# Sixteen-head attention: outputs turned a step later, queries and maxima turned in late slots, fewer stirring products

## What was changed

The outputs of a step are turned two steps later in two halves, in slots 2 and 3 (before: one step later, in slot 7), and VectorE normalizes them in slot 4, between the slot's two maxima (before: behind slot 7). The queries are put into bank 7 in slot 6 and three of the four tiles of maxima turned in slot 7, the last in slot 0 (before: all in slot 0, behind two stirring products). The stirring in the slots with exponentials alone goes. The loop gets five more bodies.

```diff
--- before.py
+++ after.py
@@ -343,7 +343,7 @@
         STEP = 8
         EXP_AFTER = STEP + 2
         EXPS = STEP * STEPS
-        BODIES = EXPS + EXP_AFTER + 6
+        BODIES = EXPS + EXP_AFTER + 11
         ALL_FIVE = -(-2 * (EXPS - EXP_AFTER) // 3) * 3
 
         def exp_bank(m):
@@ -708,7 +708,7 @@
                 .then_inc(s_vaug, 1)
             for k in range(BODIES):
                 e, s, r = k - EXP_AFTER, k // STEP - 1, k % STEP
-                done = s - 1 if r == 4 and s >= 1 else None
+                done = s - 1 if r == 4 and 1 <= s <= STEPS else None
                 if 0 <= e < EXPS:
                     exps(e, done)
                 elif done is not None:
@@ -1061,9 +1061,10 @@
                     remainder(KINDS[2])
                 if k < EXPS:
                     maxima(2 * k)
+                if r == 4 and s >= 2:
+                    output(s - 2)
+                if k < EXPS:
                     maxima(2 * k + 1)
-                if r == 7 and s >= 1:
-                    output(s - 1)
             dve.wait_ge(s_att, G - 1)
             rows_ready(T)
             residual_norm(3, in_banks(1, 3), s_lout, 0, xb, o_rows, xc, y, s_var, s_rstd, s_rows)
@@ -1435,16 +1436,24 @@
                 pe.matmul(ps[:, 3 + n % 3, :], q_max[r, g, qt * P:(qt + 1) * P], kk[r, g, a, :],
                           start=True, stop=True).then_inc(s_aps, 1)
 
-            def turn_maxima(s):
-
-                g, a = divmod(s, 2)
-                stir(7, 2)
-                pe.matmul(ps[:, 7, :], ident_r[:, :], q_max[:, g, :], start=True, stop=False, skip_group_check=True)
-                pe.wait_ge(s_amax, 16 * (s + 1))
-                for qt in range(T):
-                    last = pe.matmul(ps[:, 7, qt * P:(qt + 1) * P], mx[:, a, qt, :], ident_r[:, :],
-                                     start=False, stop=True, skip_group_check=True)
-                last.then_inc(s_mps, 1)
+            def queries_put(s):
+
+                if s >= 3:
+                    pe.wait_ge(s_onrm, s - 2)
+                elif s >= 1:
+                    pe.wait_ge(s_shift, s)
+                else:
+                    pe.wait_ge(s_vaug, 1)
+                pe.matmul(ps[:, 7, :], ident_r[:, :], q_max[:, s // 2, :], start=True, stop=False,
+                          skip_group_check=True)
+
+            def turn_maxima(s, qt):
+
+                pe.wait_ge(s_amax, 16 * s + 4 * (qt + 1))
+                last = pe.matmul(ps[:, 7, qt * P:(qt + 1) * P], mx[:, s % 2, qt, :], ident_r[:, :],
+                                 start=False, stop=True, skip_group_check=True)
+                if qt == T - 1:
+                    last.then_inc(s_mps, 1)
 
             def scores_for_exps(m):
 
@@ -1475,12 +1484,17 @@
                                      skip_group_check=True)
                 last.then_inc(s_pv, 1)
 
-            def turn_output(s):
-
-                pe.wait_ge(s_oT, s + 1)
-                for t in range(T):
+            def turn_output(s, half):
+
+                if half == 0:
+                    pe.wait_ge(s_oT, s + 1)
+                    pe.wait_ge(s_shift, min(s + 3, STEPS))
+                    if s >= 1:
+                        pe.wait_ge(s_onrm, s)
+                for t in (2 * half, 2 * half + 1):
                     last = pe.transpose(ps[:, 7, t * P:(t + 1) * P], oT[:, t * P:(t + 1) * P], ident)
-                last.then_inc(s_ops, 1)
+                if half == 1:
+                    last.then_inc(s_ops, 1)
 
             def project_values():
 
@@ -1507,7 +1521,6 @@
             place_first(1)
             stir(7, 3)
 
-            free = (s_vaug, 1)
             for k in range(BODIES):
                 e, s, r = k - EXP_AFTER, k // STEP - 1, k % STEP
                 for i in range(2):
@@ -1521,18 +1534,17 @@
                     project_values()
                 if e < 3:
                     stir(6, 3)
-                if k > EXPS and e < EXPS:
-                    stir(5, 2)
                 if 3 <= e < EXPS + 3:
                     weigh((e - 3) // 2, (e - 3) % 2)
+                if r in (2, 3) and s >= 2:
+                    turn_output(s - 2, r - 2)
+                if r == 6 and s + 1 < STEPS:
+                    queries_put(s + 1)
+                if r == 7 and s + 1 < STEPS:
+                    for qt in range(T - 1):
+                        turn_maxima(s + 1, qt)
                 if r == 0 and 0 <= s < STEPS:
-                    pe.wait_ge(*free)
-                    turn_maxima(s)
-                    free = (s_shift, s + 1)
-                if r == 7 and s >= 1:
-                    pe.wait_ge(*free)
-                    turn_output(s - 1)
-                    free = (s_onrm, s)
+                    turn_maxima(s, T - 1)
             stir(2, 5)
             turn_rows(2, att)
             stir(2, 2)
```

## The program it belongs to

```python
q, k, v, kp = (_heads(x @ W.T, B, T) for W in (W_Q, W_K, W_V, W_K_prime))
attn   = softmax(einsum('bhqd,bhkd->bhqk', q, k)  / SCALE)
attn_p = softmax(einsum('bhqd,bhkd->bhqk', q, kp) / SCALE)
out_std = einsum('bhqk,bhkd->bhqd', attn, v)
out_p   = einsum('bhqk,bhkd->bhqd', attn_p, v)
out = alpha * out_std + (1.0 - alpha) * out_p
return out.transpose(0, 2, 1, 3).reshape(B, T, C) @ W_O.T
```

## Baseline

| what | value |
|---|---|
| time, median of 3 (lowest) | 340.63 us (340.28) |
| the profiled execution: its time, its span | 341.09 us, 339.6 us |
| cores' spans | 337.4 to 339.6 us, granted clock 0.987 to 0.995 |
| busy: TensorE, VectorE, ScalarE, GpSimd | 287.3, 227.5, 177.8, 97.4 us |
| 128 reductions of maxima, L1035 | 81.0 us busy, 685 ns each, 10.9 us idle before them, 9.6 of it until L1435 |
| 128 exponentials, L688 | 69.5 us busy, 597 ns each, 15.7 us idle before them, 14.0 of it until L1461 |
| 209 stirring products, L1290 (whole kernel) | 54.8 us busy |
| granted clock of TensorE, 82 to 200 us | 1.00 |
| from 118 to 130 us: TensorE, VectorE, ScalarE busy | 11.87, 10.70, 9.76 of 12.00 us |
| from 177 to 192 us: the same | 15.00, 1.93, 10.61 of 15.00 us |

### Its profile

How to read it: one execution, slowest core, us unless ns; L and a number is a source line. 1 busy time by engine, 2 the same in 40 slices (tenths; PEclk the granted TensorE clock), 3 DMA queues, 4 the chain that set the end, 5 groups by cost and what they waited for, 6 DMA issues and landing times.

```text
span 339.6 us, 6009 instructions; the slowest of 8 cores (337.4 to 339.6 us)
## 1 busy us (share of the span) xinstructions
PE 287.3 (85%) x2221; PEld 159.1 (47%) x2221; DVE 227.5 (67%) x623; ACT 177.8 (52%) x357; POOL 97.4 (29%) x101
## 2 busy tenths in 40 slices
PE   0599999999999999999999988768778776877872
PEld 0385645544444444444443343335557353555741
DVE  3751673365888988988890047988973697897363
ACT  1273032204238887887886713376584357658510
POOL 2442209420070000000000011668641066855110
PEclk9999999999999999999999999999999999999997
DMA  6997000000232000000000000001100010110001
GB/s 143 327 316 274 13 0 3 2 0 2 77 103 54 0 3 2 0 2 0 3 2 0 2 1 0 18 16 30 34 18 2 0 31 0 34 33 15 3 0 32
DMA packets 7085, 13.53 MB, mean 40 GB/s; under 512 B 1952, under 2 KB 3104, under 8 KB 6928
## 3 DMA queue, kind: packets, MB, share of 16 engines
q1 hardware_dynamic: 6624, 12.58, 12.9%
q10 hardware_dynamic: 432, 0.57, 0.6%
HBM read 9.08 MB, written 0.26 MB: 28 GB/s over the span
## 4 chain that ended last, share of the span: by engine, by line
PE 55%; DVE 16%; issue 7%; ACT 7%; DVEq 6%; POOL 3%; DMA 3%; ACTq 0%; POOLq 0%
PE ps L1473 11%; PE ps L1435 8%; PE ps L1290 8%; PE ps L1461 5%; DMA w<-wl 3%; ACT l_p L787 3%; PE ps L1378 2%; PE ps L1297 2%; PE ps L1393 2%; PE ps L1664 2%; DVE ssq L1128 2%; DVEq L1175 2%; DVEq L1129 2%; POOL rn L560 1%; DVE arena L1143 1%
## 5 line engine op out<-in xcount | busy, mean ns | idle before, releaser
L1035 DVE TENSOR_REDUCE mx<-ps 128x1 fp32r<-128x512 f32 x128 | 81.0, 685 | 10.9 <-PE ps L1435 9.6
L688 ACT ACTIVATE arena<-ps 128x512 f32<-128x512 f32 x128 | 69.5, 597 | 15.7 <-PE ps L1461 14.0
L1290 PE MATMUL ps<-calm 128*128 128x512 bf16 x209 | 54.8, 381 | 2.3 <-ACT kT L764 2.3
L1473 PE MATMUL ps<-arena,v_aug 128*32 128x256 f32 x512 | 40.3, 390 | 0.8
L560 POOL TENSOR_TENSOR rn<-ssq,small 128x8 f32<-128x8 f32 x16 | 27.6, 1724 | 21.1 <-DVE ssq L1131 21.1
L1435 PE MATMUL ps<-kk,q_max 32*128 32x512 f32 x128 | 33.0, 495 | 0.0
L1290 PEld LDWEIGHTS ps<-calm 128*128 128x128 bf16 x209 | 18.1, 99 | 29.0 <-issue 8.1
L787 ACT ACTIVATE l_p<-ps,l_nb,l_sc 128x128 f32<-128x128 f32 x64 | 24.1, 460 | 9.1 <-DVE l_nb L1176 9.0
L1566 PE MATMUL ps<-wqkv_sb,hT 128*128 128x512 f32 x48 | 24.7, 613 | 4.1 <-ACT hT L728 2.1
L1461 PE MATMUL ps<-q_exp,kk 32*128 32x512 f32 x128 | 27.6, 411 | 0.0
L522 POOL TENSOR_TENSOR ln_rs<-ln_ve,small 128x2 f32<-128x2 f32 (+1 forms) x10 | 8.2, 824 | 59.9 <-DVE ln_ve L865 32.1
(11 more groups left out here) (241 smaller groups left out, 511.3 us busy)
## 6 DMA issues: line engine op xcount, KB each, us to landing
arena<-x SPq DMA_DIRECT2D x4, 448.0 KB, 11.0
arena<-arena SPq DMA_DIRECT2D x14, 128.0 KB, 2.4
wqkv_sb<-wqkv SPq DMA_DIRECT2D x1, 1536.0 KB, 13.8
kk<-near SPq DMA_DIRECT2D x14, 64.0 KB, 2.1
fw_sb<-fw SPq DMA_DIRECT2D x1, 682.0 KB, 14.9
wa_sb<-ew_a SPq DMA_DIRECT2D x1, 640.0 KB, 8.3
wd_sb<-ew_d SPq DMA_DIRECT2D x1, 640.0 KB, 10.3
arena<-c_rot SPq DMA_DIRECT2D x1, 512.0 KB, 9.4
```

The lines of the kernel that those rows point to most:

```text
L688: act.activation(prob[:, w % 3, 2 * jp + i, :], ps[:, exp_bank(m), :], ACT.Exp, scale=HD ** -0.5).then_inc(s_exp, 1)
L1035: dve.tensor_reduce(mx[:, s % 2, qt, c:c + 1], ps[:, 3 + n % 3, :], AX.X, ALU.max, negate=True).then_inc(s_amax, 1)
L1290: pe.matmul(ps[:, bank, :], calm[:, 0:P], calm[:, :], start=True, stop=True)
L1473: last = pe.matmul(ps[32 * j:32 * j + 32, 6, half], v_aug[:, kt, 4 * (s // 2) + j, :], prob[:, w % 3, j, half], start=(kt == 0 and h == 0) ...
```

## Forecast, written ahead of the run

TensorE and VectorE were taken to share the limit, with ScalarE limiting the slots with exponentials alone once unstirred. Savings of 4.6 + 0.5 + 3.2 = 8.3 us, all on the path, gave 332.3 us, range 329.0 to 336.0.

## Measured

Run time went down by 0.53%.

| what | before | after |
|---|---|---|
| time, median of 13 runs | 340.86 us | 339.33 us |
| ratio after to before, 95% interval | | 0.9947 [0.9936, 0.9959] |
| profiled execution, slowest core's span | 339.6 us | 337.5 us |
| granted clock, by core | 0.987 to 0.995 | 0.981 to 0.991 |
| first to last reduction of maxima (start to start) | 93.9 to 94.0 us | 95.7 to 95.8 us |

The kernel is faster by 0.5%, where 2.5% were forecast. The attention's two stretches, the same within 0.2 us on all eight cores, moved in opposite ways: the stretch with maxima is 1.8 us longer, the late one 4.3 us shorter. In a few executions the cores of one die or of both run at a lower granted clock and the time is 15 to 30 us longer; the ratios, and the medians given with the experiments, leave these out.

What follows compares the result with a forecast made beforehand.

Steps and rivals of the forecast that it cites:

- VectorE's output: In each step's VectorE work: reciprocal and product of an output about 0.7 us, beside 10.4 for 16 maxima, together 11.1 us.
- late slots: Nine slots with exponentials alone: without stirring ScalarE limits at 1.09 us a slot, 10.6 us in place of 13.8, saving 3.2.
- The failed step: Steps of the attention: each falls from 12.0 to about 11.35 us, seven steps giving 4.6 us.
- the first border: Border outside the seven counted steps: claimed to give 0.5 us beside their 4.6 us.
- The pieces' price: TensorE's turned outputs, queries and turned maxima at each border: 0.59, about 0.23 and 0.39 us, 1.2 spread over five slots.
- The slack: Plain slots: TensorE needs about 1.25 us, under VectorE's 1.3; crowded borders exceed three score banks and VectorE runs dry.
- The border's stirring: At each of eight borders: removing the stirring takes out 0.54 us, all savings counted as on the path.
- The rival: Last slots without stirring: clock falls to 1.2 GHz, nine slots cost 18 us, 342 us total; no separate chance given.

## Afterwards

### Why the prediction was wrong

The kernel got 0.5% faster (340.86 to 339.33 us) where 2.5% were forecast. Below, the attention is the stretch from the first reduction of maxima to the last turned output, 113.7 us before and 111.2 after.

The main cause: the new order of TensorE's small pieces and of VectorE's output costs 4.4 us, and eats most of what the missing stirring gives. Without the stirring at the steps' borders and in the slots with exponentials alone, and with the old order, the attention takes 106.9 us; with the new order as well it takes 111.2 us, and the kernel ends at 339.33 us in place of 334.29. In each step TensorE's pieces became 0.50 us longer (1.91 in place of 1.41 us), and VectorE's output, moved between two maxima, holds TensorE up for 0.3 us: together the 0.77 us by which a step of 12.40 us is above one of 11.63.

- **Direction, late slots: right, and sized too low.** The forecast took 3.2 us for the slots with exponentials alone, with ScalarE as the new limit at 1.09 us a slot. Taking that stirring alone out of the kernel before shortened the attention by 4.0 us. A burst of exponentials had been divided by its count, 2.73 us by 5, and it holds a gap: its starts are 0.49, 0.48, 0.68 and 0.49 us apart. Less the last one's full duration of 0.60 us, eleven in 5.50 us start 0.49 us apart, so that in the changed kernel ScalarE, at 0.98 us for two, kept up with TensorE's 1.00 us a slot.
- **The failed step: "The step should come down from 12.0 to about 11.35 us."** It went up, to 12.40. Seven steps were to give 4.6 us and the first border 0.5; the stretch with maxima became 1.8 us longer. Its terms do not give 11.35 either: VectorE's 16 maxima and output were put at 11.1 us, and four loaded slots of 1.53 us with four plain ones of 1.25 make 11.1 as well (11.3 with plain ones of 1.3), though the pieces stand in five slots. And 0.65 us a step were taken off where 0.54 us of stirring go. Four terms behind it were wrong: the next three, and the price of the stirring.
- **The pieces' price.** Spread, they were priced as in their old places: 0.59 + 0.23 + 0.39 = 1.2 us. Cut up they take 0.37 + 0.37 + 0.43 + 0.48 + 0.26 = 1.91 us. In the trace one turned tile alone takes 0.26 us, two 0.37, three 0.48, four 0.59: 0.11 a tile and 0.15 for starting anew. Turned maxima that follow the queries directly pay no such start, 0.39 for four; the queries, 0.23 behind stirring, are 0.43 alone. With the pieces of the changed kernel joined again in two places the step fell from 12.40 to 11.94 us and the attention from 111.2 to 108.7. The Trainium skill, "TensorE: Matmul & The Clock Gate", section "Single matmul latency", gives a single bf16 product (398 + N)/2.4 ns at the upper clock, 166 ns of it independent of N. The 0.15 us of a start here are close to that, though for fp32 turns, and no run here shows that it is the same thing.
- **The slack.** The forecast held VectorE to be the slower engine, 1.3 us a slot (0.65 us a maximum) against TensorE's 1.25, so that small pieces of TensorE pass unseen behind three banks of scores. It is the other way round. The 0.65 us were read from ten maxima in 6.54 us, where VectorE was reducing scores as TensorE made them; with scores waiting, five reductions in 3.07 us start 0.60 us apart ((3.07 - 0.68) / 4). VectorE can do a slot in 1.20 us, and with the output, which delays the next reduction by 0.60 us, a step in 10.2 us and not 11.1. TensorE's slot is 1.23 us and more, so it never gets ahead, and each piece lengthens the step: in the changed kernel VectorE stood idle 0.31 to 0.49 us behind each of four pieces, 9.0 us between 106 and 178 us against 5.8 before, while TensorE was busy for 71.4 of these 72.0 us. The Trainium skill, "Perfetto Trace Analysis", section "Optimization Strategy", says that the same gap repeating on the engine that should be full can mean too few buffers. The repeating gaps here are on VectorE, which is not the full engine, so they are no such sign; only the 0.3 us in which TensorE waits for VectorE, told next, could be. More score banks were not tried.
- **VectorE's output.** It was counted as work that VectorE had to do anyway. Before, it stood right behind the turned outputs, ahead of the border's long wait; the change put it between two maxima. Put one reduction earlier, it took the place of an idle 0.31 us, and the step fell from 12.40 to 12.12 us. With the outputs cut to one column the step was 12.10. In both the slot behind the output fell from 1.62 to 1.32 us: VectorE, late by the output, had made TensorE wait for a free bank there. So 0.3 us of it lay open.
- **The border's stirring, 0.54 us each, "all on the path": mis-sized.** Taken out of the kernel before, with the old order and nothing else changed, it gave 0.35 us a step and 2.9 us in all. The queries behind it cost 0.43 us without it and 0.23 with it, so that 0.20 us of each stirring came back.
- **The rival, a granted clock of 1.2 GHz in the late slots: did not happen.** The granted clock was 1.00, the level of 2.4 GHz, from 178 to 198 us on all eight cores, with and without stirring.

The two repairs account for the 4.4 us if they add; they were not run together. In the stretch with maxima, joining gave 2.9 us and placing the output 1.5, which is all of it. In the late stretch joining cost 0.2 us, so in the attention they are 2.5 and 1.5. It is not settled why the cores' time behind the attention is up to 0.7 us longer in the changed kernel's profiled execution. Its mean granted clock was 0.986 over its runs, and 0.988 over the runs of the kernel before that were taken beside the experiments.

### What to carry to other kernels

Before spreading work into an engine's "free" slots, price each piece as it will stand, alone, and not by its share of a long run: here a start cost 0.15 us against 0.11 us for a tile, and three more starts undid the idea. Spreading helps only if the producer has a lead to spend. Here it had none, as TensorE's slot of 1.23 us is slower than VectorE's 1.20, and the step followed the sum of the pieces. Read an engine's own pace from a burst in which its input is already waiting, or you read the pace of its producer. And place the consumer's side work where the producer's piece leaves it idle; a change of several parts is best timed part by part, as one of this one's parts was worth more than the whole.

### What the runs showed of the hardware

- A group of n turned 128 x 128 fp32 tiles between other products took 0.15 + 0.11 n us of TensorE's path (0.26 and 0.48 us for 1 and 3 tiles of maxima, 0.37 and 0.59 for 2 and 4 of outputs), and the four maxima's turns directly behind the 128 x 512 queries only 0.39 us.
- The 128 x 512 put of the queries took 0.23 us of the path behind two bf16 products of 128 x 512, and 0.43 us behind the fp32 products of the weighing.
- TensorE needed no stirring to keep its granted clock at 2.4 GHz in slots of 1.00 us made of 32-row scores and 32-column weighing; it was 1.00 from 178 to 198 us, with TensorE busy for 18.6 of the 20 us.
- Exponentials of 128 x 512 started 0.49 us apart ((5.50 - 0.60) / 10), though each is shown with 0.60 us.
- Reductions of 128 x 512 fp32 scores started 0.60 us apart ((3.07 - 0.68) / 4) when the scores were waiting, though each is shown with 0.68 us.
